# Edge convolution on strips of 36 rows read back from memory, in four column groups, and one buffer of queries and keys

### Which function is being tuned?

```python
gray = jnp.einsum('bchw,c->bhw', x, w)[:, None]          # x: (16, 3, 256, 256)
edges = jax.lax.conv_general_dilated(gray, scharr, window_strides=(1, 1), padding='SAME', ...)  # two 3x3 filters
edge = jnp.sqrt(jnp.square(edges)).sum(axis=1) / 2        # 256 rows of 256
h = jnp.concatenate([edge, txt], axis=1)                  # 384 tokens of 256
h = h + attention(layernorm(h))    # 16 heads of 16, causal, window 64, alibi
h = h + experts(layernorm(h))      # 8 experts, 2 per token, and a shared one
```

### What does the change do?

Gray is written, with a border of zeros, to a scratch tensor in memory, in its high and its low part. From there six transfers for each image read strips: each of eight blocks of 32 output rows gets 36 input rows, and these rows are held three times, shifted by 0, 1 and 2 columns, on 108 partitions. One matmul then contracts rows and shifts together and gives 32 output rows; four blocks go to four column groups of PE. Twelve matmuls of 32 output columns stand for each filter and half where ten of 128 stood. The seam and the banded matrices go, and their setup on DVE with them. The buffers of queries and keys, two of each before, become one of each.

```diff
-            def load_seam(n):
-                need(sp, s["gray_lo"], n + 1)
-                for f in range(2):
-                    row_of = 0 if f == 0 else P - 1
-                    for a, g in enumerate((gray_h, gray_l)):
-                        for b in range(2):
-                            at = 32 * f + 6 * a + 3 * b
-                            line = g[row_of:row_of + 1, 1 - f, 0:IMG]
-                            sp.dma_start(seam[at:at + 3, :], shifted(line)).then_inc(s["seam"], 16)
+            def strips(n):
+                sp.wait_ge(s["gray_lo"], n + 1)
+                for a in range(2):
+                    sp.dma_start(gray_d[a, 1:IMG + 1, :].rearrange("(f p) w -> p f w", p=P), gray_hl[:, a]).then_inc(s["gray_st"], 16)
+                sp.wait_ge(s["gray_st"], 64 + 32 * n + 32)
+                for a in range(2):
+                    for dx in range(3):
+                        line = gray_d[a, 0:DXR, dx:dx + IMG]
+                        src = bass.AP(tensor=line.tensor, offset=line.offset, ap=[line.ap[0], [32 * (IMG + 2), BLK], [1, IMG]])
+                        sp.dma_start(strip[DXR * dx:DXR * (dx + 1), a], src).then_inc(s["strip"], 16)
...
             def conv(n, f, filters=range(2)):
-                pe.wait_ge(s["gray_lo"], n + 1)
-                pe.wait_ge(s["seam"], 128 * n + 128)
+                pe.wait_ge(s["strip"], 96 * n + 96)
                 for q in filters:
-                    o = ps[:, FB + f, q * IMG:(q + 1) * IMG]
-                    for dx in range(3):
-                        i = 3 * q + dx
-                        nc.tensor.matmul(o, band_h[:, i, :], gray_h[:, f, dx:dx + IMG], start=dx == 0, stop=False)
-                        nc.tensor.matmul(o, band_h[:, i, :], gray_l[:, f, dx:dx + IMG], start=False, stop=False)
-                        nc.tensor.matmul(o, band_l[:, i, :], gray_h[:, f, dx:dx + IMG], start=False, stop=False)
-                    r = slice(32 * f, 32 * f + 12)
-                    last = nc.tensor.matmul(o, seam_w[r, q, :], seam[r, :],
-                                            start=False, stop=True)
+                    for step, (w, a) in enumerate(((conv_h, 0), (conv_h, 1), (conv_l, 0))):
+                        for b in range(4):
+                            last = nc.tensor.matmul(ps[32 * b:32 * b + 32, FB + f, q * IMG:(q + 1) * IMG], w[0:KR, q, :], strip[0:KR, a, 4 * f + b, :],
+                                                    start=step == 0, stop=step == 2, skip_group_check=True)
...
             def gray_high(n):
                 act.wait_ge(s["gray"], n + 1)
-                need(act, s["conv"], 2 * n)
-                need(act, s["seam"], 128 * n)
-                nc.scalar.copy(gray_h[:, :, 1:IMG + 1], gray).then_inc(s["gray_hi"], 1)
+                act.wait_ge(s["gray_st"], 64 + 32 * n)
+                nc.scalar.copy(gray_hl[:, 0, :, 1:IMG + 1], gray).then_inc(s["gray_hi"], 1)
...
-            def q_low(n, par, c):
+            def q_low(n, c):
                 dve.wait_ge(s["q_hi"], 4 * n + 2 * c + 2)
+                need(dve, s["st"], 16 * n + 8 * c - 8)
                 for pr in range(2):
-                    nc.vector.scalar_tensor_tensor(q_l[:, par, pr, c], qs[:, :], parity[:, pr:pr + 1], q_h[:, par, pr, c],
+                    nc.vector.scalar_tensor_tensor(q_l[:, pr, c], qs[:, :], parity[:, pr:pr + 1], q_h[:, pr, c],
                                                    ALU.mult, ALU.subtract).then_inc(s["q_lo"], 1)
...
             for q in range(2):
-                for dx in range(3):
-                    i = 3 * q + dx
-                    tap = [filt[:, 9 * q + 3 * dy + dx:9 * q + 3 * dy + dx + 1] for dy in range(3)]
-                    link(nc.vector.tensor_scalar(band[:, i, :], shift[:, 0, :], tap[0], None, ALU.mult))
...
+                link(nc.vector.tensor_scalar(conv_f[:, q, :], sel[:, 0, :], taps[:, 3 * q:3 * q + 1], None, ALU.mult))
+                for dy in (1, 2):
+                    link(nc.vector.scalar_tensor_tensor(conv_f[:, q, :], sel[:, dy, :], taps[:, 3 * q + dy:3 * q + dy + 1], conv_f[:, q, :], ALU.mult, ALU.add))
```

More of the change, by code:

```diff
@@ L45 @@
 FB = 6
+DXR = 36
+KR = 3 * DXR
+BLK = 8
 def tile_count(tokens, experts):
@@ L65, in program @@
 def program(nc, x, txt, scharr, qkv_w, qkv_b, proj_w, proj_b, gate_w, gate_b, w1, b1, w3, b3, w2, b2,
-            sw1, sb1, sw3, sb3, sw2, sb2, k_ident, k_shift, k_seam_sel, k_seam_part, k_mask_a, k_mask_t, k_aug_l, k_aug_c,
+            sw1, sb1, sw3, sb3, sw2, sb2, k_ident, k_sel, k_own_dx, k_mask_a, k_mask_t, k_aug_l, k_aug_c,
             k_parity, k_before, k_tri, k_ebase, k_tile, out):
@@ L78, in program @@
     h1_d = nc.dram_tensor("h1_scratch", (B, P, T, C), F32, kind="Internal").ap()
+    gray_d = nc.dram_tensor("gray_scratch", (2, IMG + 4, IMG + 2), F16, kind="Internal").ap()
     x2_d = nc.dram_tensor("x2_scratch", (B, P, 2, KC, N), F16, kind="Internal").ap()
@@ L134, in program @@
             parity = sa("parity", [P, 2])
[L135 to L142, removed]
+            filt = sa("filt", [P, 6, 3])
+            own_dx = sa("own_dx", [P, 3])
+            taps = sa("taps", [P, 6])
+            conv_h = sa("conv_h", [P, 2, 32], F16)
+            conv_l = sa("conv_l", [P, 2, 32], F16)
+            strip = sa("strip", [P, 2, BLK, IMG], F16)
             bq4 = sa("bq4", [P, 6])
@@ L155, in program @@
             gray = xin[:, :, 0]
-            gray_h = sa("gray_h", [P, 2, IMG + 2], F16)
-            gray_l = sa("gray_l", [P, 2, IMG + 2], F16)
+            gray_hl = sa("gray_hl", [P, 2, 2, IMG + 2], F16)
             ab = sa("ab", [P, 2, IMG])
@@ L169, in program @@
             qs = sa("qs", [P, N])
[L170 to L173, removed]
+            q_h = sa("q_h", [P, 2, 2, N], F16)
+            q_l = sa("q_l", [P, 2, 2, N], F16)
+            k_h = sa("k_h", [P, 2, N], F16)
+            k_l = sa("k_l", [P, 2, N], F16)
             v_pad = sa("v_pad", [P, T, HEADS, 2 * HD])
@@ L182, in program @@
             flat = prob[:, :, :, :].rearrange("p a g n -> p (a g n)")
[L183 to L186, removed]
+            sel = flat[:, 0:3 * 32].rearrange("p (j n) -> p j n", j=3)
+            conv_f = flat[:, P:P + 2 * 32].rearrange("p (j n) -> p j n", j=2)
+            tap_f = flat[:, 2 * P:2 * P + 18].rearrange("p (j n) -> p j n", j=6)
             rows_b1 = flat[0:EA, 8 * P:11 * P].rearrange("p (c n) -> p c n", c=HC)
@@ L238, in program @@
             "bias_done", "filt_done", "chain", "w_in", "w_hi", "w_lo",
-            "x_in", "txt_in", "gsum", "gray", "gray_hi", "gray_lo", "seam", "conv", "absd", "edge", "hp", "var1", "rst1", "xn1", "xT", "xTh", "xTl",
+            "x_in", "txt_in", "gsum", "gray", "gray_hi", "gray_lo", "gray_z", "gray_st", "strip", "conv", "absd", "edge", "hp", "var1", "rst1", "xn1", "xT", "xTh", "xTl",
             "qk", "q_ev", "vps", "vaug", "q_hi", "k_hi", "q_lo", "k_lo", "smax", "mx", "mxT", "aug", "st", "exp", "av",
@@ L251, in program @@
             "cacc", "cfirst", "cdone", "co0", "co1")}
-        N_CONST, N_CONST2 = 10, 8
+        N_CONST, N_CONST2 = 9, 8
         def mm3(out_ap, lh, ll, rh, rl, start, stop):
@@ L325, in _ @@
             sp.dma_start(rows_qb[:, :], qkv_b.rearrange("(j p) -> j p", p=P)).then_inc(s["nat_in"], 16)
-            sp.dma_start(filt[:, :], scharr.rearrange("a b c d -> b (a c d)").to_broadcast([P, 18])).then_inc(s["consts"], 16)
-            for dst, src in ((ident, k_ident), (shift, k_shift), (seam_sel, k_seam_sel), (seam_part, k_seam_part), (parity, k_parity), (mask_a, k_mask_a), (mask_t, k_mask_t),
+            sp.dma_start(filt[:, :, :].rearrange("p j n -> p (j n)"), scharr.rearrange("a b c d -> b (a c d)").to_broadcast([P, 18])).then_inc(s["consts"], 16)
+            for dst, src in ((ident, k_ident), (sel, k_sel), (own_dx, k_own_dx), (parity, k_parity), (mask_a, k_mask_a), (mask_t, k_mask_t),
                              (aug_l, k_aug_l), (aug_c, k_aug_c)):
@@ L342, in _ @@
             load_txt(0)
+            sp.wait_ge(s["gray_z"], 1)
+            for a in range(2):
+                sp.dma_start(gray_d[a, 0:1, :], gray_hl[0:1, a, 0, :]).then_inc(s["gray_st"], 16)
+                sp.dma_start(gray_d[a, IMG + 1:IMG + 4, :], gray_hl[0:3, a, 0, :]).then_inc(s["gray_st"], 16)
             for dst, src in ((bv, row(qkv_b[2 * C:3 * C])), (pb, row(proj_b)), (sb2b, row(sb2)), (gb, row(gate_b))):
@@ L352, in _ @@
                 sp.dma_start(f[E:EA, 0:HID], row(bs)).then_inc(s["rb_in"], 16)
-            def load_seam(n):
-                need(sp, s["gray_lo"], n + 1)
-                for f in range(2):
-                    row_of = 0 if f == 0 else P - 1
-                    for a, g in enumerate((gray_h, gray_l)):
-                        for b in range(2):
-                            at = 32 * f + 6 * a + 3 * b
-                            line = g[row_of:row_of + 1, 1 - f, 0:IMG]
-                            sp.dma_start(seam[at:at + 3, :], shifted(line)).then_inc(s["seam"], 16)
-            load_seam(0)
```

(145 more changed lines are left out.)

2 lines of the change are left out of this document (removed).

### Where does the old version spend its time?

One profiled execution on the slowest core, in us unless ns is written; L12 is line 12 of the kernel. 1 busy time (PEld: TensorE's weight loads), 2 busy tenths in 40 slices (PEclk: granted clock), 3 DMA queues, 4 the chain that ended last, 5 costly groups with the idle time before them and its releaser, 6 DMA issues.

```text
span 1404.6 us, 43271 instructions
## 1 busy us (share of the span) xinstructions
PE 1172.1 (83%) x15146; PEld 908.5 (65%) x15147; DVE 912.8 (65%) x2335; ACT 619.3 (44%) x1441; POOL 472.1 (34%) x609
## 2 busy tenths in 40 slices
PE   1588787787787888898889860899999999999997
PEld 1356565565565665665666540799999999966665
DVE  5355676676676777776777655466666666657776
ACT  1233442442343344334433320566666666644443
POOL 0333453563573433312332133011111111146665
PEclk8699999999999999999999985899999999999998
DMA  3211212212221121111111013332323232426665
GB/s 128 81 33 59 82 47 78 86 47 81 82 74 54 55 70 47 51 65 60 47 62 40 24 54 119 100 88 78 90 75 90 75 90 75 127 85 215 209 207 168
DMA packets 70612, 119.29 MB, mean 85 GB/s; under 512 B 9362, under 2 KB 49874, under 8 KB 70482
## 3 DMA queue, kind: packets, MB, share of 16 engines
q1 hardware_dynamic: 53618, 67.75, 14.3%
q0 software_dynamic: 16864, 49.60, 11.5%
HBM read 68.88 MB, written 48.23 MB: 83 GB/s over the span
## 4 chain that ended last, share of the span: by engine, by line
PE 53%; issue 14%; DVE 13%; POOL 10%; ACT 4%; SPq 2%; DMA 2%; ACTq 0%; DVEq 0%; POOLq 0%
PE ps L256 13%; PE ps L258 12%; PE ps L257 12%; PE ps L580 5%; POOL w_l L1533 3%; PE ps L528 3%; POOL xs_scratch L1501 2%; ACT prob L874 2%; PE ps L741 2%; DVE mx L1161 1%; POOL w_h L1529 1%; PE ps L559 1%; SPq L364 1%; PE ps L496 1%; PE ps L536 1%
## 5 line engine op out<-in xcount | busy, mean ns | idle before, releaser
L1467 POOL TENSOR_TENSOR one_p<-zero 128x1 f32<-128x1 f32 x114 | 24.0, 211 | 491.8 <-DVE yo L1388 306.6
L256 PE MATMUL ps<-xe_h,w_h 128*128 128x256 f16 (+1 forms) x672 | 184.0, 274 | 1.3 <-issue 0.9
L258 PE MATMUL ps<-xe_h,w_l 128*128 128x256 f16 (+1 forms) x672 | 183.7, 273 | 0.0
L257 PE MATMUL ps<-xe_l,w_h 128*128 128x256 f16 (+1 forms) x672 | 183.7, 273 | 0.0
L1376 DVE TENSOR_TENSOR hT_l<-hs,hT_h 128x256 f16<-128x256 f32 (+3 forms) x216 | 98.0, 454 | 122.2 <-ACT hs L972 118.8
L1161 DVE TENSOR_REDUCE mx<-ps 128x4 f32<-128x768 f32 (+1 forms) x192 | 154.9, 863 | 25.6 <-PE ps L528 24.9
L963 ACT ACTIVATE u<-ps,bias 128x256 f32<-128x256 f32 (+3 forms) x216 | 106.9, 495 | 142.5 <-PE ps L258 141.6
L874 ACT ACTIVATE prob<-ps 128x512 f32<-128x512 f32 x256 | 132.0, 603 | 80.8 <-PE ps L559 80.8
L256 PE MATMUL ps<-w_h,hT_h 128*128 (+3 forms) x480 | 132.1, 275 | 9.2 <-DVE hT_l L1376 9.1
L1369 DVE SCALAR_TENSOR_TENSOR prd<-ps,bias,u 128x256 f32<-128x256 f32 (+3 forms) x216 | 110.2, 510 | 40.8 <-ACT u L963 27.1
L258 PE MATMUL ps<-w_h,hT_l 128*128 (+3 forms) x480 | 131.4, 274 | 0.0
(11 more groups left out here) (216 smaller groups left out, 3061.2 us busy)
## 6 DMA issues: line engine op xcount, KB each, us to landing
xg<-xs_scratch SPq DMA_DIRECT2D x56, 256.0 KB, 3.0
ys_scratch<-yo POOLq DMA_DIRECT2D x56, 256.0 KB, 2.8
xin<-in_x_dram SPq DMA_DIRECT2D x32, 384.0 KB, 4.0
h_scratch<-h SPq DMA_DIRECT2D x16, 384.0 KB, 2.4
x_scratch<-x SPq DMA_DIRECT2D x16, 384.0 KB, 2.4
x2c<-x_scratch SPq DMA_DIRECT2D x16, 384.0 KB, 3.3
h1c<-h_scratch SPq DMA_DIRECT2D x16, 384.0 KB, 3.1
out_dram<-acc SPq DMA_DIRECT2D x16, 384.0 KB, 2.7
```

Of the source, the lines that this page charges most:

```text
L256: nc.tensor.matmul(out_ap, lh, rh, start=start, stop=False)
L257: nc.tensor.matmul(out_ap, lh, rl, start=False, stop=False)
L258: return nc.tensor.matmul(out_ap, ll, rh, start=False, stop=stop)
```

### What were the times without the change?

| what | before |
|---|---|
| median of 3 runs | 1410.33 us (1405.48 to 1411.7) |
| the profiled execution's own time | 1406.28 us |
| its span | 1404.6 us |
| PE busy | 1172.1 us (83%) |
| DVE busy | 912.8 us (65%) |
| ACT busy | 619.3 us (44%) |
| POOL busy | 472.1 us (34%) |

### Did it help?

Slower: a run takes 1.3% more time than it did.

The changed kernel takes 1427.54 us (median of 4 runs, 1425.51 to 1427.9), the kernel before 1410.64 us beside it. The ratio is 1.0129, with a 95% interval of 1.0106 to 1.0152: slower by 1.3%, about 17 us, and 3.5 us beyond the upper end of the range that was predicted. The span of the profiled execution is 1426.3 us, 21.7 us more than before.

What follows compares the result with a forecast made beforehand. Bound taken: the late GpSimd weight-split chain in about seven images, the exponentials in later ones. Delayed images +3, later ones -3, start -2, single buffer 0: together about -2 us, giving 1408 us, range 1394 to 1424.

Steps and rivals of the forecast that it cites:

- the later images: Loop over images: eight later images gain 0.3 us each, about -3 us, since the transfers still fit into the slack.
- its strongest way to the slower side: Short strip rows (512 B) move slowly and collide with weight loads: 3 us more in seven images, later slack used up; about 1430 us.
- Images with a weight split: Seven delayed images: trip through memory adds 4 to 5 us, faster convolution saves; 0 to +1 us each, about +3 together.
- the three groups: Three of four convolution groups between seam wait and score pass: 1.5 to 2 us instead of 5.3, 3.4 less per delayed image.
- The gain of the column groups: Convolution as four side-by-side groups of 32 output columns: 3.4 us less per delayed image, up to 0.7 for the fourth group.
- The start: At the start, forty matmuls less on the chain and shorter filter setup, against the longer transfer: about -2 us.
- The single buffer of queries and keys: In the loop over images, its added waits are already met by the order of the work: 0 us.

### Why was the prediction wrong?

**The main cause.** The kernel got slower because the new trip of gray through memory lies on the cycle that sets the time of one image, and it is longer than the seam transfers that it replaces. From the end of gray's low part to the start of the convolution it takes 10.4 to 12.4 us in the images with a weight split (mean 11.3; 6.7 before), and 10.4 to 11.3 us in four of the last six. In the changed kernel with PE's code shifted by tiny matmuls, 1428.56 us, leaving out the trip alone gave 1367.15 us, 61.4 us less; leaving out the seam of the kernel before took that one from 1406.48 to 1372.21 us, 34.3 us less. The difference of 27 us is more than the whole loss of 17 us (22 us with the code shifted). With stores and loads made but three of four convolution groups not waiting for them, it took 1377.01 us, 51.6 us less: the price is mainly the wait, not the traffic.

**Where the forecast failed: the later images.** It said that the longer transfers still fit into the slack there, and gave these images -0.3 us each. It gave no figure for that slack; its rows show one image, and in the kernel before two kinds follow each other:

```profile
557.00 1.13 POOL L1493 TENSOR_TENSOR gray_l<-xin,gray_h 128x512 f16<-128x512 f32 x1 [7.75 <-ACT gray_h L902]
557.63 0.62 PE L524 MATMUL ps<-k_h,q_h 32*128 32x128 f16 x12 [2.23 <-issue]
...
568.16 0.28 PE L483 MATMUL ps<-gray_h,band_h 128*128 128x256 f16 x1 [0.31 <-DVE v_pad L1140]
...
604.58 1.13 POOL L1493 TENSOR_TENSOR gray_l<-xin,gray_h 128x512 f16<-128x512 f32 x1 [7.76 <-ACT gray_h L902]
...
612.97 0.28 PE L483 MATMUL ps<-gray_h,band_h 128*128 128x256 f16 x1 [0.29 <-DVE v_pad L1140]
```

In the image of its rows the low part of gray ended at 558.13 and the convolution began at 568.16, 10.0 us. That image stands at a start of the loop, where PE sat idle for 2.23 us ahead of its first matmul. In the next one the low part ended at 605.71 and the convolution began at 612.97: 7.3 us of slack, less than the 10 to 11 us that the forecast itself gave the trip. In the changed kernel the trip took 10.4 to 11.3 us in the four of the last six images that stand away from a loop start, and PE waited 3.5 to 4.4 us for strips in each. In the two at a loop start the convolution began 12.2 and 13.3 us behind the low part and waited for DVE, not for strips. The last six intervals between ends of gray's low part took 2.4 us more each, 288.6 against 274.2 us, where the forecast had them 1.8 us shorter in all: 16 of the 19.5 us by which it missed. With the code shifted they took 287.7 us, and 276.5 with the trip left out, so 11.2 us of it is the trip. Some 2 to 3 us more may be the single buffer: the kernel before with that part alone took 277.5 us for them. These are single traced executions.

The forecast had named the used-up slack as part of its strongest way to the slower side, with 1430 us, and gave slower by over 0.5% only 0.28. That 1430 lies so near the measured time is partly luck: 21 of its 22 us stood in seven images with weight splits, which lost 11.0 us, and hardly anything in the later ones, which lost 14.4.

**Images with a weight split: mechanism right, size too small.** For the trip 10 to 11 us were expected and 10.4 to 12.4 measured, 11.3 in the mean; for the three groups 1.5 to 2 us, and 2.0 was measured, in place of 5.3. The forecast also took 10 to 11 less 6.6 to be 4 to 5 us; it is 3.4 to 4.4, and 4.6 was measured. From the low part to the score pass an image lost 1.3 us in the mean (13.4 against 12.1). The forecast was 0 to +1 us an image, and the seven intervals with weight splits gave +1.6 each (365.8 against 354.8). What was left out is the clock of PE behind a long wait. Windows of one microsecond (stretch, length, busy time of PE, PEld, DVE, ACT and POOL, then PE's granted clock, DMA share, GB/s), first of the changed kernel, then two of the kernel before:

```profile
322.00:323.00 1.00, 0.00 (x0) 0.00 (x0) 0.61 (x5) 0.73 (x3) 0.00 (x0) 1.00 0.06 15
...
325.00:326.00 1.00, 0.00 (x0) 0.00 (x0) 0.93 (x5) 0.00 (x0) 0.88 (x1) 0.50 0.77 194
326.00:327.00 1.00, 0.00 (x0) 0.00 (x0) 0.56 (x4) 0.00 (x0) 0.00 (x0) 0.50 0.77 193
...
329.00:330.00 1.00, 0.00 (x0) 0.00 (x0) 0.00 (x0) 0.00 (x0) 0.00 (x0) 0.50 1.10 281
...
332.00:333.00 1.00, 1.00 (x19) 0.61 (x16) 0.42 (x1) 0.16 (x1) 0.00 (x0) 0.50 0.06 16
```

```profile
328.00:329.00 1.00, 1.00 (x8) 0.70 (x6) 0.00 (x0) 0.00 (x0) 0.00 (x0) 0.59 1.03 363
329.00:330.00 1.00, 1.00 (x10) 0.62 (x8) 0.00 (x0) 0.39 (x1) 0.00 (x0) 1.00 0.24 83
```

PE had been idle since 320.8, and its granted clock went from 2.4 to 1.2 GHz during the wait of 9.23 us. The twelve mask matmuls of the next score pass then took 1.77 us, where they took 1.06 in the kernel before: its clock had fallen too, but was back at 1.00 by 329, within its longer convolution (325.30 to 330.60). From the third image's wait on, these masks take 1.06 us in every image of the kernel before, and 1.3 to 1.9 us in every image of the changed one. The mean granted clock is 0.90 against 0.95 over 60 to 480 us, and 0.93 against 0.99 over 480 to 740, so the later images pay for it too.

**The gain of the column groups: right in size.** Twelve matmuls of 32 columns pass in about 0.33 us at full clock where ten of 128 columns took 1.30, and PE is busy for 38 us less. But with the transfers left out of both kernels the whole change was worth only 5.1 us (1372.21 against 1367.15; 2 us by their ratios to the kernel before, not clear of noise): in a later image the score pass behind the convolution then waited 1.75 us for the exponentials. The Trainium skill, "TensorEngine Tiling (Array Packing)", section Key Properties, says that tiles can load weights and multiply in parallel; the trace agrees, with four groups of 256 columns in about 0.11 us.

**The start: right direction, too small.** -2 us were expected of a shorter setup of the filters and a shorter convolution; the third image's gray was ready 6.0 us earlier. The forecast spoke of forty matmuls less; PE in fact does 128 more in all (15274 against 15146), narrower ones that pass faster.

**The single buffer of queries and keys: 0 expected, some 3 us measured** (1409.89 against 1406.26 us with that part alone).

**A thing not foreseen that turned out not to be the cause.** The changed kernel has a second idle stretch of 2.1 to 2.5 us behind each of five loop starts. Moving PE's code with tiny matmuls removed it and gained nothing (1428.56 us), as the wait for strips grew from 74.7 to 81.7 us and the first idle stretch grew at three of the loop starts. In the kernel before, such a shift brought a second stretch of 2.4 to 2.6 us and cost 14 us (1420.24 against 1406.26); the wait for the seam took up only 6.0 us there.

What stays open: how much of the some 10 us at most that the unwaited traffic cost is contention, and how much is the 10.7 us that its fourth group still waited. Nor is it shown how far the image loads, issued right behind the strips at 326.5, lengthen the trip: at 193 GB/s the 864 KB of strips, moving since 324, would be in by an estimated 328.6, but the DMA engines were fully busy until PE started at 330.04. A trip with the image loads held back, on all 16 DMA engines, or with the high part sent ahead of the low one, wasn't tried.

### What carries over to other kernels?

Before a short hand-over inside a loop is replaced by a store and a load through memory, measure the slack between its producer and its consumer in every kind of iteration, not in one: here it was 10.0 us in an iteration at the loop's start and 7.3 in the next, and the new trip took 10.4 us and more. Count also what the wait does to the clock behind it: here twelve matmuls went from 1.06 to as much as 1.89 us. Time saved on the engine behind such a hand-over counts only up to the next wait: with the transfers left out of both kernels, the faster convolution and the rest of the change brought 2 to 5 us. When two versions of a long looped kernel are compared, look for idle "issue" time just behind the loop starts first, since a shift of the code alone moved the old kernel by 14 us.

### What did the hardware show that was not expected?

- **Idle time at a loop start depends on where the code lies.** PE sits idle for 2.1 to 2.6 us at the start of a turn of the loop in both kernels. In the kernel before, a second stretch of up to 0.9 us follows some 37 matmuls later; with 48 instructions more ahead of the loop it follows 11 matmuls later and takes 2.4 to 2.6 us. In the changed kernel it came 13 matmuls behind the start, and with 64 instructions more it was gone, but the first stretch was then 3.7 to 4.1 us at three of five starts. The Trainium skill, "Runtime: NRT & Kernel Launch", section Instruction fetch mechanics, says that instructions come in blocks of 256 and that a taken branch to a block outside the window forces a fetch before execution goes on. The trace agrees in that 48 more instructions brought the second stretch forward by some 26 matmuls, each with its weight load; why the first one grew with 64, no run here shows.
- **Strips moved at 193 GB/s with the DMA engines busy for 0.77 of the time** (window 326 to 327 above), when strips made up nearly all of the traffic; between 628 and 629 us, with the image loads behind them, it was 302 GB/s at 0.93. The Trainium skill, "DMA: Bandwidth & Descriptors", section Why a DMA increments its semaphore by 16 and not by 1, says that a transfer uses the largest number of engines up to 16 that divides the slowest dimension of both its sides; for the 36 partitions of a strip that gives an estimated 12 of 16, or 0.75, and the share of 0.77 agrees.
